# A perceiver layer on one core: every engine's list of items in a new order, with new PSUM banks and offsets

### Which function is being tuned?

```python
# x (128, 32, 256), ctx_1024 (128, 257, 256), all float32
x = x + xattn(layernorm(x), ctx_1024, ctx_1024)   # 16 heads of 16, softmax over 257 keys, biases, Wo
x = x + attn(layernorm(x))                        # 16 heads of 64: features softmax(f), softmax(-f), clamped
                                                  # from below; causal linear attention: o = qf.cumsum(kf v) / z; Wo
x = x + ffn(layernorm(x))                         # router: gelu, top 8 of 64 slots, softmax; slot input by einsum;
                                                  # GRU (sigmoid, sigmoid, tanh); slot values back to tokens, wo
```

### Which lines change?

The lists of all four engines are replaced by other permutations of the same items, the PSUM bank of every item is assigned anew, and AHEAD goes from 0 to 2: P0, P1 and other items may now run for a tile one or two ahead of the turn's number. The functions that issue the items are untouched.

```diff
--- before.py
+++ after.py
@@ -93,31 +93,30 @@
 
 ORDERS = {
     "pe": """
-        PV.1@-1 T.0.1@-2 T.1.1@-2 3d@-3 AT.0@-2 ST.3@-1 AT.1@-2 T.2.0@-2 AV.0@-2 PV.2@-1 T.3.0@-2
-        T.2.1@-2 3s@-3 T.3.1@-2 AT.2@-2 AV.1@-2 AT.3@-2 PV.3@-1 P1 AV.2@-2 AV.3@-2 3e@-3 3f@-3 C1@-1 P2
-        Y.0@-2 Y.1@-2 3g.0@-3 3h.0@-3 3g.1@-3 C2@-1 W@-2 C3@-1 K.0 VB.0 A.0 L2b@-1 K.1 F.0@-1 VB.1
-        3h.1@-3 A.1 F.1@-1 V.0@-1 F.2@-1 ST.0 3i@-3 K.2 P4 3j@-3 ST.1 F.3@-1 K.3 A.2 VB.2 3b@-2 T.0.0@-1
-        PV.0 ST.2 A.3 T.1.0@-1 VB.3 3c@-2 V.1@-1
+        PV.3 AT.2@-1 3s@-2 AT.1@-1 AV.2@-1 C1 3e@-2 AT.3@-1 P2@1 3f@-2 AV.1@-1 3g.0@-2 AV.3@-1 C2 Y.0@-1
+        3h.0@-2 Y.1@-1 3g.1@-2 C3 W@-1 3h.1@-2 P4@1 K.1@1 VB.1@1 L2b K.0@1 F.1 VB.0@1 A.0@1 F.0 V.0 ST.0@1
+        A.1@1 K.2@1 F.3 ST.1@1 3i@-2 F.2 PV.0@1 A.2@1 3j@-2 ST.2@1 K.3@1 PV.1@1 T.0.0 3b@-1 VB.3@1 T.1.0
+        VB.2@1 A.3@1 AT.0 3c@-1 ST.3@1 AV.0 3d@-1 V.1 P1@2 T.1.1 T.3.0 T.0.1 T.3.1 PV.2@1 T.2.0 T.2.1
     """,
     "act": """
-        ST.2@-1 T.1.0@-2 3c@-3 V.1@-2 T.0.1@-2 VB.3@-1 T.1.1@-2 PV.0@-1 3d@-3 ST.3@-1 T.2.0@-2 T.3.0@-2
-        T.2.1@-2 PV.1@-1 T.3.1@-2 PV.2@-1 P1 PV.3@-1 3e@-3 3f@-3 C1@-1 Y.0@-2 Y.1@-2 3g.0@-3 P2 C2@-1
-        CS.0 3h.0@-3 CS.1 K.0 VB.0 L2b@-1 K.1 3g.1@-3 CS.2 VB.1 CS.3 F.0@-1 3h.1@-3 V.0@-1 F.1@-1 3i@-3
-        ST.0 K.2 F.2@-1 ST.1 K.3 VB.2 3b@-2 T.0.0@-1 F.3@-1
+        F.3@-2 F.2@-2 ST.2@-1 3b@-3 K.3@-1 T.0.0@-2 T.1.0@-2 VB.3@-1 VB.2@-1 PV.1@-1 PV.0@-1 3c@-3 ST.3@-1
+        V.1@-2 T.0.1@-2 3d@-3 T.3.0@-2 T.2.0@-2 T.2.1@-2 T.1.1@-2 PV.2@-1 PV.3@-1 P1 T.3.1@-2 3e@-3 C1@-1 P2
+        3f@-3 C2@-1 Y.0@-2 CS.1 Y.1@-2 3g.0@-3 CS.0 3h.0@-3 K.1 3g.1@-3 L2b@-1 VB.1 K.0 CS.3 3h.1@-3 CS.2
+        VB.0 F.1@-1 V.0@-1 ST.0 K.2 F.0@-1 ST.1 3i@-3
     """,
     "dve": """
-        A.3@-1 G.2@-2 G.3@-2 P0 PV.1@-1 N.2@-2 3d@-3 VB.3@-1 AT.0@-2 N.3@-2 AT.1@-2 3w@-3 P0x AV.0@-2
-        3s@-3 AT.2@-2 PV.2@-1 AT.3@-2 PV.3@-1 P1 AV.1@-2 AV.2@-2 AV.3@-2 C1@-1 3e@-3 C1e@-1 Y.0@-2
-        3g.0@-3 Y.1@-2 3h.0@-3 C2@-1 P3 W@-2 C3@-1 L2a@-1 3S.0@-3 L2x@-1 K.0 3g.1@-3 L2b@-1 VB.0 A.0
-        F.0@-1 K.1 3h.1@-3 VB.1 F.1@-1 G.0@-1 3S.1@-3 F.2@-1 A.1 G.1@-1 3j@-3 3a@-2 N.0@-1 P4 3x@-2 K.2
-        F.3@-1 A.2 VB.2 PV.0 N.1@-1 3b@-2 K.3
+        AT.2@-2 3s@-3 P1 AT.1@-2 AV.2@-2 C1@-1 3e@-3 C1e@-1 AT.3@-2 AV.1@-2 AV.3@-2 3g.0@-3 C2@-1 Y.0@-2
+        Y.1@-2 3h.0@-3 P3 3g.1@-3 W@-2 C3@-1 L2a@-1 P4 L2x@-1 3S.0@-3 L2b@-1 3h.1@-3 K.1 VB.1 F.1@-1 K.0
+        VB.0 A.0 F.0@-1 3S.1@-3 G.1@-1 A.1 P0@1 K.2 F.3@-1 G.0@-1 F.2@-1 A.2 3j@-3 3a@-2 N.0@-1 3x@-2 N.1@-1
+        P0x@1 PV.1 PV.0 G.3@-1 3b@-2 K.3 G.2@-1 A.3 AT.0@-1 N.3@-1 VB.2 VB.3 3d@-2 N.2@-1 AV.0@-1 PV.2 3w@-2
+        PV.3
     """,
     "pool": """
-        ST.1@-1 N.2@-2 N.3@-2 ST.2@-1 P0 PV.0@-1 ST.3@-1 PV.1@-1 PV.2@-1 PV.3@-1 C1@-1 C1e@-1 3h.0@-3
-        CS.0 3S.0@-3 CS.1 L2a@-1 P2 P3 CS.2 3h.1@-3 3S.1@-3 P4 N.0@-1 CS.3 3a@-2 3x@-2 ST.0 N.1@-1
+        P0 CS.3@-1 N.0@-2 ST.1@-1 3x@-3 ST.2@-1 N.3@-2 3a@-3 N.2@-2 PV.1@-1 PV.0@-1 ST.3@-1 PV.2@-1 PV.3@-1
+        C1@-1 C1e@-1 P2 CS.1 3h.0@-3 3S.0@-3 CS.0 L2a@-1 3h.1@-3 P3 CS.2 3S.1@-3 P4 N.1@-1 ST.0
     """,
 }
-AHEAD = 0
+AHEAD = 2
 BEHIND = 3
 
 def stage_of(kind):
@@ -156,10 +155,10 @@
 
 
 BANKS = """
-    PV.1:7 T.0.1:3 T.1.1:6 3d:5 AT.0:1 ST.3:3 AT.1:2 T.2.0:0 AV.0:6 PV.2:7 T.3.0:2 T.2.1:1 3s:3 T.3.1:4
-    AT.2:0 AV.1:3 AT.3:1 PV.3:6 P1:2 AV.2:7 AV.3:4 3e:6 3f:0 C1:1 P2:0 Y.0:5 Y.1:3 3g.0:7 3h.0:6 3g.1:2 C2:1
-    W:3 C3:6 K.0:0 VB.0:7 A.0:5 L2b:1 K.1:3 F.0:2 VB.1:4 3h.1:1 A.1:5 F.1:7 V.0:3 F.2:4 ST.0:1 3i:3 K.2:7
-    P4:3 3j:0 ST.1:5 F.3:0 K.3:2 A.2:3 VB.2:7 3b:1 T.0.0:6 PV.0:5 ST.2:3 A.3:6 T.1.0:1 VB.3:0 3c:5 V.1:2
+    PV.3:3 AT.2:1 3s:6 AT.1:0 AV.2:1 C1:7 3e:5 AT.3:0 P2:1 3f:4 AV.1:6 3g.0:2 AV.3:0 C2:5 Y.0:4 3h.0:3 Y.1:1
+    3g.1:0 C3:7 W:6 3h.1:1 P4:0 K.1:5 VB.1:4 L2b:2 K.0:3 F.1:7 VB.0:6 A.0:1 F.0:0 V.0:5 ST.0:3 A.1:1 K.2:6
+    F.3:4 ST.1:2 3i:1 F.2:0 PV.0:5 A.2:6 3j:1 ST.2:2 K.3:4 PV.1:1 T.0.0:6 3b:7 VB.3:0 T.1.0:1 VB.2:5 A.3:2
+    AT.0:4 3c:1 ST.3:6 AV.0:2 3d:1 V.1:3 P1:5 T.1.1:0 T.3.0:4 T.0.1:1 T.3.1:7 PV.2:3 T.2.0:1 T.2.1:4
 """
 BANKS = {(word.split(":")[0]): int(word.split(":")[1]) for word in BANKS.split()}
 
```

### What does the profiler show before the change?

The page is one execution under the profiler, slowest core; times in us unless marked ns, Lnnn a source line. Parts: engine busy times, 40 slices in busy tenths (PEclk is TensorE's granted clock), DMA queues, the critical chain, the costliest instruction groups (busy, mean ns, idle before and its releaser), DMA issues.

```text
span 2182.1 us, 56471 instructions
## 1 busy us (share of the span) xinstructions
PE 1915.1 (88%) x17382; PEld 1565.7 (72%) x17382; DVE 1867.1 (86%) x4066; ACT 1383.4 (63%) x4078; POOL 1265.7 (58%) x1018
## 2 busy tenths in 40 slices
PE   4799988989888988988989988898988898998985
PEld 3677776777777777777777777677777677777753
DVE  4589998898899898898898889889889889889973
ACT  2476766666667766667666666666666766666742
POOL 3666566565556565556665656656555656555631
PEclk8799999999999999999999999999999999999986
DMA  6010000000000000001000000000000000000000
GB/s 208 28 36 20 30 26 30 29 17 18 30 25 30 30 29 8 27 25 29 30 29 8 27 30 25 30 29 15 20 30 25 30 30 29 8 27 25 8 3 5
DMA packets 40719, 61.88 MB, mean 28 GB/s; under 512 B 8928, under 2 KB 18016, under 8 KB 40032
## 3 DMA queue, kind: packets, MB, share of 16 engines
q1 hardware_dynamic: 40544, 60.26, 8.7%
HBM read 55.78 MB, written 4.46 MB: 28 GB/s over the span
## 4 chain that ended last, share of the span: by engine, by line
PE 34%; DVE 30%; issue 22%; POOL 9%; ACT 2%; DVEq 1%; SPq 1%; DMA 1%; POOLq 0%
PE psum L1217 29%; PE psum L1402 4%; DVE ks_lo L998 4%; DVE s_new L1201 3%; DVE arg L1096 2%; DVE lg L1139 2%; DVE nmax L1014 2%; DVE vs_lo L1004 2%; POOL gu L680 2%; DVE arg L1082 2%; POOL gu L684 2%; POOL cs_lo L634 2%; DVE fsum L1088 2%; DVE gu L1198 1%; DVE fmx L1079 1%
## 5 line engine op out<-in xcount | busy, mean ns | idle before, releaser
L664 POOL TENSOR_TENSOR arg<-arg,fsum 128x1024 f32<-128x1024 f32 x128 | 249.3, 1957 | 214.9 <-DVE fsum L1090 214.9
L643 POOL TENSOR_TENSOR ps_lo<-pf,ps_hi 128x1024 f16<-128x1024 f32 x128 | 287.3, 2245 | 86.6 <-ACT pf L778 86.6
L800 ACT ACTIVATE arg<-psum,fmx 128x64 f32<-128x64 f32 x1024 | 310.2, 365 | 4.9 <-DVE arg L1082 4.8
L1402 PE MATMUL psum<-ident,arg 128*128 128x128 f32 x1024 | 171.9, 309 | 107.4 <-DVE vs_lo L1004 106.2
L800 ACT ACTIVATION_READ_ACCUMULATOR arg<-psum,fmx 128x1 f32 x1024 | 260.5, 258 | 0.0
L1402 PEld LDWEIGHTS psum<-ident,arg 128*128 128x128 f32 x1024 | 136.3, 164 | 114.9 <-issue 107.7
L819 ACT COPY featT<-psum 128x512 f32<-128x512 f32 x256 | 153.9, 604 | 86.5 <-PE psum L1402 85.8
L1014 DVE TENSOR_REDUCE nmax<-psum 128x4 bf16<-128x1024 f32 x128 | 155.2, 1213 | 54.3 <-PE psum L1217 54.3
L634 POOL TENSOR_TENSOR cs_lo<-ctx_in,cs_hi 128x512 f16<-128x512 f32 x128 | 179.9, 1407 | 21.2 <-ACT cs_hi L748 21.1
L757 ACT ACTIVATE ks_hi<-psum,bkc 128x256 f16<-128x256 f32 x256 | 111.5, 506 | 124.6 <-PE psum L1217 124.6
L648 POOL TENSOR_TENSOR oms_lo<-om,oms_hi 128x288 f16<-128x288 f32 x128 | 93.7, 733 | 155.6 <-ACT oms_hi L785 155.6
(11 more groups left out here) (274 smaller groups left out, 6971.2 us busy)
## 6 DMA issues: line engine op xcount, KB each, us to landing
ctx_in<-in_ctx SPq DMA_DIRECT2D x128, 256.0 KB, 3.1
kv_last<-kv_last_scratch SPq DMA_DIRECT2D x128, 64.0 KB, 1.9
x_in<-in_x SPq DMA_DIRECT2D x32, 128.0 KB, 2.0
out<-y_out SPq DMA_DIRECT2D x32, 128.0 KB, 1.7
arg<-in_aWq SPq DMA_DIRECT2D x1, 1024.0 KB, 4.8
featT<-in_aWk SPq DMA_DIRECT2D x1, 1024.0 KB, 7.3
ctx_in<-in_aWv SPq DMA_DIRECT2D x1, 1024.0 KB, 6.0
arg<-in_aWo SPq DMA_DIRECT2D x1, 1024.0 KB, 9.5
```

What stands on the lines that cost most here:

```text
L643: g.tensor_tensor(ps[1][:, b % 2], pf[:, b % 2], ps[0][:, b % 2], ALU.subtract)\
L664: g.tensor_tensor(f, f, fsum[:, c, 1].rearrange("p h s -> p (h s)").unsqueeze(2) .to_broadcast([P, 16, HD]), ALU.mult).then_inc(*pool_at[" ...
L800: last = s.activation(arg[:, c, h, 1], bank("F", c)[:, h * HD:(h + 1) * HD], ACT.Exp, bias=fmx[:, c, 1, h:h + 1], scale=-1.0, accum_out=fs ...
L1402: last = pe.transpose(out[:, h * P:(h + 1) * P], arg[:, c, 4 * i + h].rearrange("p s f -> p (s f)"), ident[:])
```

### What were the times without the change?

| what | before |
|---|---|
| time, median of 3 (range) | 2184.43 us (2184.22 to 2184.59) |
| span of the profiled execution | 2182.1 us |
| TensorE busy (PE) | 1915.1 us, 88% |
| VectorE busy (DVE) | 1867.1 us, 86% |
| ScalarE busy (ACT) | 1383.4 us, 63% |
| GpSimd busy (POOL) | 1265.7 us, 58% |
| chain of waits that ended last | PE 34%, DVE 30%, issue 22%, POOL 9% |

### What was expected?

The prediction took TensorE and VectorE to be both nearly full and waiting in turns. From 2184 us it took 64 for TensorE's waits and added 4 for the start: 2124 us, 8 times in 10 between 2078 and 2188.

### Faster or slower?

Change in run time: -10.7%.

The changed kernel takes 1950.76 us (median of 4, 1948.66 to 1951.12) against 2184.39 us: ratio 0.8926, 95% interval 0.8913 to 0.8939, so 234 us less.

What follows compares the result with a forecast made beforehand.

Steps and rivals of the forecast that it cites:

- The instructions stay, so neither busy time should move; only these gaps can: In 64 us of the steady part, TensorE (57.3 to 57.7 us) and VectorE (57.1 to 57.3) stay as busy; idle may shrink.
- the largest gap: TensorE's wait of 3.8 us a tile behind the VectorE step VB.3, which the new order could remove.
- TensorE's transposes T.2.0 wait through bank 0: T.2.0 reuses bank 0, last read by VB.3; moving it to bank 1 can remove 3.8 us a tile.
- TensorE's second wait: 1.5 us a tile for the S step of 3S.1 ahead of item 3i; placing 3i later can remove it.
- Half of TensorE's two listed waits: Of 5.3 us a tile, 2.3 us counted as saved over about 28 full tiles: 64 us less.
- The direction: Whole kernel: faster by over 0.2% had chance 0.75, within 0.2% 0.06, slower 0.19.
- The feared wait of TensorE for a row maximum: VectorE runs F.3, G.0, F.2 before A.2; if such costs exceed savings by 1.5 us a tile, 2226 us; slower: 0.19.
- The start: Starting the query stage one to two turns ahead adds a light turn at the beginning; 4 us allowed.

### Why was the prediction wrong?

The main cause of the 234 us: in the old order GpSimd's long instructions (1.2 to 4 us each) and VectorE's steps on SBUF fell together, and each such step waited inside its own record. The new order moved them apart, and VectorE's busy time fell from 57.9 to 50.6 us a tile. With only GpSimd's long instructions replaced by short ones, in the old order and banks, the kernel took 1957 us, and 1991.5 us when they were as long in sum as before: 197 to 230 us less without any change of order. These two leave part of GpSimd's results out; with all of the computation, and each of the long instructions cut into two or four, the old order took 2045.7 us, 143 us less.

- **"The instructions stay, so neither busy time should move; only these gaps can" is the step that failed.** VectorE's busy time went from 1867.1 to 1654.1 us, because the durations in the trace held waits: a small step that masks row maxima in SBUF took 575 ns on average before and 236 after, one step over 64 elements 1700 and 255. TensorE's went from 1915.1 to 1844.7 us, in part because without the largest gap its clock did not drop (an estimated 1.7 of 2.5 us a tile; the cause of the rest is open).
- **That TensorE's transposes T.2.0 wait through bank 0 for a VectorE step, VB.3, was seen rightly; that a new bank takes the wait away was not.** With only that bank exchanged the old kernel took 2187.3 us against 2186.6: the wait moved to other results of VectorE, which was late by 3.6 us that two steps had lost to GpSimd. TensorE's second wait, for the last step of the slot layer's GRU (3S.1), had the same root: that step took 2.02 us instead of 0.42, and the wait was gone in the old order too once GpSimd's instructions were short.
- **The size was therefore far too small.** Half of TensorE's two listed waits was to be counted, 2.3 us a tile (half of 5.3 is in fact 2.65, which makes 74 us instead of 64). A tile got 8.5 us shorter: 6.0 us of TensorE's idle time and 2.5 us of its busy time. From the first output to the last the kernel takes 248 us less, where the sum had 64.
- **The direction held, but not for the reason given**, as the bank alone gave nothing. The feared wait of TensorE for a row maximum (A.2, ahead of ST.2) did not come: after the change TensorE idles 0.4 us a tile.
- **The start was priced too low**: the first output comes at 246 us instead of 230.5, 16 us later, where 4 us were allowed.

That VectorE's length matters was tested from the other side as well: with 8 us a tile of reductions that nobody uses put ahead of those steps, the new order took 2208.9 us. What the order gives apart from this is small: with GpSimd's instructions short in both orders, the new one is 20 us faster (1936.6 against 1957.0 us). Not tried: the new lists with the old banks, or one engine's list alone.

### What carries over to other kernels?

Before taking an engine's busy time as a floor, compare the shortest and the mean duration of the same instruction. Where a small SBUF step of VectorE takes several times its shortest (here 1.78 us against 0.17), look for a GpSimd instruction that overlaps it and ends with it. If there is one, either move the two apart in the order, or cut GpSimd's long instructions: in this kernel cutting them into two or four gave 6.5% with the order untouched, although GpSimd itself became busier.

### What did the runs show of the hardware?

- Such waits are counted as busy time of VectorE, and hardly any idle time is listed ahead of these steps (0.0 us in all for mx); what gives them away is the spread of durations and that the ends coincide (1024.79 us for a VectorE step of 16 elements, 1024.75 us for the GpSimd instruction).
- VectorE gets in between back-to-back GpSimd instructions: with pieces of 0.66 to 1.15 us on average the mx step, which masks 16 row maxima in SBUF, took 353 ns on average against 575 with whole ones, and 201 and 248 ns in two runs with pieces over 16 elements.
- A gap of 3.89 us on TensorE cost more than itself: the granted clock over the 4.83 us behind it was 0.65, of which the 3 us from 1031.0 to 1034.0 us ran at 0.50, that is at 1.2 GHz.
